# Mamba's convolution: two of its taps move from ScalarE to VectorE

### Which function is being tuned?

```python
x = x + 0.5 * _L0_ffn_ref(_layernorm(x), ...)
x = x + _L0_attn_ref(_layernorm(x), ...)
x = x + 0.5 * _L0_ffn_ref(_layernorm(x), ...)
...
xpad = jnp.pad(xBC, ((0, 0), (D_CONV - 1, 0), (0, 0)))
conv = sum((conv_w[:, k] * xpad[:, k:k + l, :] for k in range(D_CONV))) + conv_b
xBC = jax.nn.silu(conv)
...
dt = jax.nn.softplus(dt + dt_bias)
y = ssd(xh * dt[..., None], A * dt, Bm, Cm, CHUNK)
```

### Which lines change?

ScalarE's `tap` and its semaphore are gone. VectorE does the first product of blocks 1 and 2 itself, as it did for block 0; nothing else moves.

```diff
-            def tap(k, u, b):
-
-                wait(act, m_xc, QT * (k - 1) + b + 1)
-                act.wait_ge(m_xr, NX * k + b + 1)
-                act.activation(CV[:, b, :], XR[u][:, b, 3:515], ACT.Copy, scale=sm("convw")[:, 4 * b + 3:4 * b + 4]
-                               ).then_inc(m_tap, 1)
-
...
-                if ahead:
-                    tap(n, v, 1)
                 if back2:
                     h_T(k - 2)
...
-                if ahead:
-                    tap(n, v, 2)
                 if back2:
                     gate(k - 2, 0)
...
                 w = sm("convw")[:, 4 * b:4 * b + 4]
-                if b == 0:
-                    link(dve.tensor_scalar(CV[:, c, :], XR[u][:, b, 3:515], w[:, 3:4], None, ALU.mult))
-                else:
-                    dve.wait_ge(m_tap, (NX - 1) * k + b)
+                link(dve.tensor_scalar(CV[:, c, :], XR[u][:, b, 3:515], w[:, 3:4], None, ALU.mult))
                 for t in (0, 1):
                     link(dve.scalar_tensor_tensor(CV[:, c, :], XR[u][:, b, t:t + 512], w[:, t:t + 1],
                                                   CV[:, c, :], ALU.mult, ALU.add))
```

More of the change, by code:

```diff
@@ L309, in macaron @@
          m_nw, m_h, m_hn, m_hT, m_ht, m_ga, m_up, m_sg, m_at, m_dn, m_xh, m_fx, m_set, m_sqh, m_alog, m_diag, m_wT,
-         m_wt, m_fold, m_cw, m_hist, m_tap) = (
+         m_wt, m_fold, m_cw, m_hist) = (
             sem("m_" + n) for n in
             ("un unT ut ip xr z sz cvd cvp xc va ee rd da col c3 e3 sl tx r xt cm ex xd xw mt y st s u gy gt gc o sq seed"
-             " nw h hn hT ht ga up sg at dn xh fx set sqh alog diag wT wt fold cw hist tap").split())
+             " nw h hn hT ht ga up sg at dn xh fx set sqh alog diag wT wt fold cw hist").split())
         block = ctx.enter_context(nc.Block())
```

### What does the profiler show before the change?

How to read it: one execution, slowest core, us unless ns; L and a number is a source line. 1 busy time by engine, 2 the same in 40 slices (tenths; PEclk the granted TensorE clock), 3 DMA queues, 4 the chain that set the end, 5 groups by cost and what they waited for, 6 DMA issues and landing times. The chain is left out here.

```text
span 1481.5 us, 32445 instructions
## 1 busy us (share of the span) xinstructions
PE 1277.6 (86%) x8731; PEld 1078.4 (73%) x8732; DVE 966.4 (65%) x3097; ACT 878.4 (59%) x2250; POOL 742.9 (50%) x1151
## 2 busy tenths in 40 slices
PE   4399999799767799999999999999788999998950
PEld 4399999799645566666666777666567999998950
DVE  7744565477466688888877778897627645555642
ACT  5256666466555667776667876667435666664620
POOL 0775627475245555535353333345760474774745
PEclk9899999899988899999999999999999999999985
DMA  9933423244100000000000000001001343442452
GB/s 343 376 105 97 111 86 120 79 119 110 44 15 15 10 10 12 15 1 1 2 1 2 1 1 2 1 11 62 34 39 50 91 121 97 124 119 85 120 155 69
DMA packets 120256, 105.77 MB, mean 71 GB/s; under 512 B 13616, under 2 KB 107824, under 8 KB 119600
## 3 DMA queue, kind: packets, MB, share of 16 engines
q1 hardware_dynamic: 103728, 70.49, 15.5%
q0 software_dynamic: 16384, 33.59, 8.0%
HBM read 49.50 MB, written 54.53 MB: 70 GB/s over the span
## 5 line engine op out<-in xcount | busy, mean ns | idle before, releaser
L450 POOL DMA_INDIRECT xs<-arena,pos x256 | 248.0, 969 | 193.3 <-DVE pos L1570 117.1
L462 POOL DMA_INDIRECT arena<-ys,pos x256 | 246.2, 962 | 189.8 <-DMA ys<-arena 114.0
L1098 PE MATMUL bank<-W,arena 128*128 x2432 | 300.0, 277 | 1.9 <-DVE arena L1619 1.9
L1073 PE MATMUL bank<-arena 128*128 128x128 f32 x2432 | 299.4, 277 | 2.1 <-ACT arena L680 2.1
L1073 PEld LDWEIGHTS bank<-arena 128*128 128x128 f32 x2432 | 286.4, 193 | 3.3 <-ACT arena L680 3.2
L1098 PEld LDWEIGHTS bank<-W,arena 128*128 128x128 f32 x2432 | 286.9, 194 | 2.3 <-issue 2.3
L1619 DVE TENSOR_SCALAR arena<-bank,arena 128x128 f32<-128x128 f32 x608 | 171.3, 344 | 148.8 <-PE bank L1073 95.8
L689 ACT ACTIVATE arena<-W 128x516 f32 x304 | 177.2, 641 | 64.7 <-ACT arena L695 30.4
L695 ACT ACTIVATE arena<-bank,arena 128x128 f32<-128x128 f32 x608 | 172.5, 374 | 2.5 <-PE bank L1073 2.5
L680 ACT ACTIVATE arena<-bank 128x256 f32<-128x256 f32 (+1 forms) x152 | 62.5, 411 | 183.6 <-PE bank L1057 148.4
L1639 DVE TENSOR_TENSOR arena<-bank,B 128x128 f32<-128x128 f32 x304 | 74.1, 285 | 78.2 <-PE bank L1098 73.2
(11 more groups left out here) (270 smaller groups left out, 2379.1 us busy)
## 6 DMA issues: line engine op xcount, KB each, us to landing
arena<-xs SPq DMA_DIRECT2D x152, 128.0 KB
ys<-arena SPq DMA_DIRECT2D x152, 128.0 KB
xs<-arena SPq DMA_DIRECT2D x2, 3584.0 KB, 39.1
W<-w2p SPq DMA_DIRECT2D x2, 2048.0 KB, 12.1
xs<-arena SPq DMA_DIRECT2D x1, 4096.0 KB, 29.0
xs<-arena,pos POOLq DMA_INDIRECT x256, 2.3
arena<-ys,pos POOLq DMA_INDIRECT x256, 2.6
out<-X SPq DMA_DIRECT2D x6, 512.0 KB, 6.3
```

Source lines behind the costliest of these rows:

```text
L450: pool.indirect_dma_start(out=xs[c], out_offset=bass.IndirectOffsetOnAxis(ap=pos[g][:, w, t:t + 1], axis=0), in_=xn_tile(c, t), in_offset= ...
L462: pool.indirect_dma_start(out=rows[:, w, :], out_offset=None, in_=ys[c], in_offset=bass.IndirectOffsetOnAxis(ap=pos[c % GROUPS][:, w, t:t ...
L1073: last = pe.matmul(psHid[par][a][:, h * P:(h + 1) * P], w1c[2 * r + a][:, h * P:(h + 1) * P], xT[par][:, a * P:(a + 1) * P], start=True, s ...
L1098: last = pe.matmul(psOut[par][:, a * P:(a + 1) * P], Hh[par][:, h, a * P:(a + 1) * P], W2[:, ds(e[a], 1), h, :], start=(h == 0), stop=(h = ...
```

### How fast was the old version?

| | |
|---|---|
| median of 3 runs | 1477.65 us (1477.59 to 1482.38) |
| profiled execution | 1483.44 us, span 1481.5 us |
| busy in the span | PE 86%, DVE 65%, ACT 59%, POOL 50% |
| ScalarE's taps (L774) | 32, started between 403.9 and 1016.0 us |
| VectorE's three added taps (L1773, L1775), in the Mamba stage | L1773: 96 instructions, 72.0 us, mean 750 ns |
| VectorE's waits for ScalarE's tap | 0.2 us in all, once |

### Did it help?

New time over old: 1.005, so close to no change.

The changed kernel is a little slower: 1487.45 us (1484.52 to 1493.36, 9 runs) against 1478.85 us (1477.59 to 1483.62, 9 runs) for the kernel before in the same sessions. The ratio is 1.005, with a 95% interval of 1.0035 to 1.0065: a loss of 5 to 10 us, 7.4 us in the middle (the medians lie 8.6 us apart). The profiled execution took 1487.88 us, with a span of 1486.0 us.

The account below looks back on a forecast made before the run. The prediction took TensorE to set most of the pace. It counted only a side effect on GpSimd's chain, 0.2 us in each of 16 steps, 3.2 us added, for 1481 us, range 1475 to 1489.

Parts of the forecast that it names:

- another case: Strongest slower case: the whole 0.80 us reaches TensorE in every step, adding 12.8 us, for 1490 us.
- relief of ScalarE would give nothing: ScalarE's two taps of 0.713 us per step, 22.8 us over 16 steps, lie mostly off the path.
- GpSimd's rates would be the way: GpSimd's small operations, for which the triangles wait, are pushed later, and TensorE with them: 0.2 us in each step.
- How the multiplies would act: Two more multiplies inside GpSimd's chain stretch its operations and may push it by up to 2 x 0.40 us.
- VectorE's idle 3.04 us: VectorE's wait for TensorE before the gated product at step's end mostly swallows its 0.97 us more per step.
- the sum: Only the push on GpSimd's chain counted: a quarter of 0.80 us, 0.2 us in each of 16 steps, 3.2 us.

Follow-up runs that it names:

- the settled one: The kernel before, ScalarE's taps kept, with VectorE writing the two products once more for quads 4 to 12 and 15 only: 1485.09 us, ratio 1.0026.

### Why was the prediction right in kind and too small in size?

The forecast was 1481 us within 1475 to 1489, and the kernel took 1487.45 us. The main cause of the loss is the 0.97 us of work (two multiplies of 0.48 us) that VectorE got ahead of the adds of the last convolution block it handles, in every step. VectorE works in order, so this reached TensorE in two ways. In the settled steps, those of quads 4 to 12 and 15 (a quad is the four token tiles that one step prepares), it went through the rates, GpSimd's chain of 18 small operations for the scan's step sizes, on which the triangles and the decay matmul wait. In the loaded steps of quads 3, 13 and 14 it went past the rates, by results that VectorE itself delivered late, since its list was full there. With VectorE's two multiplies added and ScalarE's two taps left in place, the kernel took 1487.97 us, as the changed one did (1487.45 us). With the multiplies added for quads 0 to 3, 13 and 14 only it was 1.0015 times the kernel before, and for the other quads only 1.0026 times.

That the time fell inside the range is in part luck. The upper end was priced for another case, 0.80 us through the rates in every step; the larger part of what was found comes from a term that the forecast put at almost nothing.

- **That relief of ScalarE would give nothing** was right. VectorE had waited for a tap once, for 0.2 us, and ScalarE's later work waits for GpSimd and TensorE: with the taps kept beside the multiplies the ratio was 1.0053, against 1.005 without them.

- **That GpSimd's rates would be the way** was right. The forecast took 0.2 us in each of 16 steps, 3.2 us. Measured, it is 0.4 us or more in four of the ten settled steps (quads 4, 6, 8 and 15), 0.18 in one and less than 0.1 us either way in the rest, 1.9 us in all. The rates end 0.39 to 0.48 us later in quads 4, 6, 8, 10 to 12 and 15, and no later in quads 5 and 9. In quad 6 the last operation went from 0.21 to 0.61 us, the decay matmul's wait from 0.83 to 1.22 us, and the step from 39.71 to 40.10 us. In quads 10 to 12 the decay matmul did not wait when it was reached, so the later rates cost nothing there. With two terms of the rates' polynomial left out in both kernels, quads 6, 8 and 15 take the same with the change and without it, within 0.02 us.

- **How the multiplies would act** was told wrongly. The forecast had them stretch GpSimd's operations by running beside them, up to 2 x 0.40 us. But with a statistics operation of 0.49 us in their place, beside which a rate operation kept its 0.22 us, the loss was the same (ratio 1.006) and so was the last rate operation (0.61 us). The stretching that counts is done by the convolution's own adds, which read two tiles from SBUF; the multiplies moved them. A multiply itself stretched one rate operation of the changed kernel, in quad 14, to 0.46 us, where no triangle waited for the rates; the others that started during one took 0.20 to 0.22 us. The Trainium skill says in "SBUF — State Buffer", section "Who interferes with whom", that a VectorE instruction with two SBUF inputs contends with a GpSimd instruction that reads SBUF, and that the later one waits for the end of the first. The trace agrees: the third add of quad 6 in the changed kernel ends at 659.30 us (658.55 + 0.75) and the rate operation beside it at 659.38 us (658.77 + 0.61).

- **That VectorE's idle 3.04 us, before the last gated product of a step, would swallow its 0.97 us** is the step that failed. It was read from one settled step, and there it held: the idle time became 2.79 us. But VectorE's list is not the same in all steps. In quad 3 it also holds eight residual additions and four statistics of the first expert layer, and in quads 13 and 14 the routing of the second. There TensorE is held up by VectorE: by 0.76 us for a gated product in quad 3, by 0.57 us in quad 13 for a silu that had waited 0.62 us for the last add, and in quad 14 by 1.75 us for a silu that had waited 1.55 us for it (1.28 and 0.69 us with the multiplies left out there). These three steps lost 1.24, 1.02 and 0.94 us, 3.2 us together: the term that the sum left out. (Quads 4 and 5 hold such additions too, but lost only 0.48 and 0.05 us, and not by a wait for VectorE: there the decay matmul waits 1.95 and 1.41 us for what follows the rates.)

- **That the rates were the only way to lose**, as the sum had it, is answered by shortening them. With two terms of their polynomial left out, the changed kernel took 1476.87 us and the one before 1474.10 us. The decay matmul of quad 6 then waits 0.33 or 0.34 us in both, and the change costs 2.8 us by the medians, whose ranges overlap. In the traces quads 13 and 14 still lose 0.92 and 1.01 us, and quads 4 and 5 now 1.60 and 1.46 us, with TensorE waiting 0.81 and 0.78 us for VectorE's gated product (0.03 and 0.12 us without the change): once the rates are short, VectorE's list is what ends last there.

The two terms make 5.1 us, at the lower end of the 5 to 10 us measured; the middle is 7.4 us. Where the other 2 us lie was not found: no further step shows them, and the executions of one kernel differ by more (1477.59 to 1483.62 us before).

### What carries over to other kernels?

An engine's idle time in a typical step says what one more microsecond costs in that step alone: look for the steps in which its list is longest, and price those by themselves. When work is added to an engine that runs in order, ask first which of its later operations move, and what they then lie beside; here the added work itself held up almost nothing, and the adds that it moved did. A chain of small GpSimd operations beside VectorE operations that read two tiles from SBUF is paced by those operations and not by its own durations.

### What did the runs show of the hardware?

A rate operation on GpSimd over 128 x 16 elements takes 0.21 us alone. Started 0.22 us after a 0.75 us add with two SBUF inputs it takes 0.61 us, and ends 0.08 us after the add. Since it ends with the add and its successor starts 0.18 us later, beside the next add, the rates advance by one operation per add: the three last in the changed kernel start at 657.24, 657.98 and 658.77 us, 0.74 and 0.79 us apart, where an operation alone needs 0.21 + 0.18 = 0.39 us.

What the VectorE operation is decides. Started 0.10 us after a multiply of 128 x 512 elements (0.49 us, one tile read from SBUF and one written), a rate operation took 0.46 us; started 0.10 us after a statistics operation (0.50 us, one tile of 128 x 324 read and six columns written), 0.22 us. The first stands once in each of the three kernels that multiply in quad 14 (0.46, 0.47 and 0.46 us), the second is a single case.

TensorE's granted clock fell in the middle of the loop. From quad 4 on the steps in which it fell differ from profile to profile: quads 11 and 14 in the kernel before, quad 7 in the one after, quads 4 and 10 in the settled one. The windows of the kernel before around one such place (busy us by engine, then the clock):

```profile
850.00:860.00 10.00, 9.53 (x45) 5.93 (x43) 9.55 (x24) 7.96 (x20) 4.64 (x14) 1.00 0.01 2
860.00:864.00 4.00, 4.00 (x15) 2.85 (x14) 2.03 (x5) 1.55 (x3) 0.00 (x0) 0.57 0.00 0
864.00:874.00 10.00, 10.00 (x58) 7.13 (x58) 3.62 (x12) 9.29 (x26) 4.42 (x13) 1.00 0.01 2
```

TensorE was busy 9.53 of the 10 us before it fell towards the lower level (1.2 GHz), and the clock was back within 4 us. The step took 41.89 us, against 40.01 us for the same step of the changed kernel, in which the clock stayed up. One such stretch cost 1.9 us here, as much as the change costs in all settled steps together, so a single pair of profiles could not have measured this change: their spans differ by 4.5 us, the medians by 8.6 us.
